# Hypergraph counts kept as 16-bit whole numbers, with the features as TensorE's weights and the counts streamed in two halves

### Which function is being tuned?

```python
def hyper(x, node_idx, edge_idx, W1, W2):          # node_idx = src, edge_idx = dst
    D = segment_sum(ones, node_idx, 3125)          # degrees
    B = segment_sum(ones, edge_idx, 6250)
    D_inv, B_inv = where(D > 0, 1 / D, 0), where(B > 0, 1 / B, 0)
    def conv(x, W):
        xt = x @ W                                 # 3125 x 64
        e = B_inv[:, None] * segment_sum(xt[node_idx], edge_idx, 6250)
        return D_inv[:, None] * segment_sum(e[edge_idx], node_idx, 3125)
    return conv(relu(conv(x, W1)), W2)

x = layernorm(x + tag(x, src, dst, edge_weight))
x = layernorm(x + relational(x, src, dst, edge_type))
x = layernorm(x + hyper(x, src, dst, ...))
x = layernorm(x + message_passing(x, edge_attr, src, dst))
```

### Which lines change?

The two count matrices are stored as unsigned 16-bit numbers, and the staging for them has four buffers instead of two. In the hypergraph passes whole rows of blocks (128 x 3200) are loaded as 16-bit into a ring of five and turned to fp32 in a ring of three: in the first pass by ScalarE alone, with row sums taken on the way, in the other three the first 1664 columns by ScalarE and the last 1536 by VectorE. TensorE loads 64 columns of features as weights and streams the counts, the two halves in turn, into PSUM partitions 0 to 63 and 64 to 127. The sums are then transposed, so they are copied to SBUF and turned back by 25 matmuls against the identity. The degrees come from row sums that ScalarE takes beside its copies, no longer from a column of ones. Declarations of semaphores and small tiles are left out below.

```diff
+SBUFS = 4
+
+HALF = [(0, 13), (13, 25)]
+UR, FR = 5, 3
...
-        cnt_d = dram("cnt_d", (ROWS, ROWS))
-        cnt_s = dram("cnt_s", (ROWS, ROWS))
+        cnt_d = dram("cnt_d", (ROWS, ROWS), U16)
+        cnt_s = dram("cnt_s", (ROWS, ROWS), U16)
...
-        stage_c = at(3200, 4 * SECW).rearrange("p (m b c) -> p m b c", m=2, b=2)
+        stage_c = at(3200, SBUFS * SECW, U16).rearrange("p (m b c) -> p m b c", m=2, b=SBUFS)
...
+        u_ring = at(15000, UR * ROWS // 2, U16).rearrange("p (k c) -> p k c", k=UR)
+        f_ring = at(15000 + UR * ROWS // 2, FR * ROWS).rearrange("p (k c) -> p k c", k=FR)
+        accT = at(1600, HALF[0][1] * P)
...
-                    for k in range(ND, len(DENSE)):
-                        load_matrix(k, cnt_s if k % 2 == 0 else cnt_d)
+                    for r in range(4 * NB):
+                        matrix, b = cnt_d if r // NB % 2 else cnt_s, r % NB
+                        if r >= UR:
+                            for h in range(2):
+                                sp.wait_ge(half_made[h], r - UR + 1)
+                        sp.dma_start(u_ring[:, r % UR, :], matrix[b * P:(b + 1) * P, :]).then_inc(u_in[r % UR], 16)
...
-                        sp.wait_ge(c_copied, d * NS + hi)
-                        sp.dma_start(cnt_d[d * P:(d + 1) * P, c0:c1], stage_c[:, 0, u % 2, 0:c1 - c0])\
-                            .then_inc(c_stored[0][u % 2], 16)
+                        sp.wait_ge(c_copied, 2 * (d * NS + hi))
+                        sp.dma_start(cnt_d[d * P:(d + 1) * P, c0:c1], stage_c[:, 0, u % SBUFS, 0:c1 - c0])\
+                            .then_inc(c_stored[0][u % SBUFS], 16)
                         sp.dma_start(cnt_s.rearrange("(k p) c -> p k c", p=P)[:, c0 // P:c1 // P, d * P:(d + 1) * P],
-                                     stage_c[:, 1, u % 2, 0:c1 - c0].rearrange("p (k c) -> p k c", c=P))\
-                            .then_inc(c_stored[1][u % 2], 16)
+                                     stage_c[:, 1, u % SBUFS, 0:c1 - c0].rearrange("p (k c) -> p k c", c=P))\
+                            .then_inc(c_stored[1][u % SBUFS], 16)
...
+            def hyper_pass(n):
+
+                m, k = DENSE.index(n), n - 8
+                pe.wait_ge(hop_in, m + 1)
+                pe.wait_ge(acc_saved, n)
+                zero_acc(6)
+                for b in range(NB):
+                    r = k * NB + b
+                    for h in range(2):
+                        pe.wait_ge(half_made[h], r + 1)
+                    for q in range(4):
+                        for h in range(2):
+                            c0, c1 = (HALF[h][0] + 4 * q) * P, min(HALF[h][0] + 4 * q + 4, HALF[h][1]) * P
+                            if c0 < c1:
+                                last = nc.tensor.matmul(ps[h * F:(h + 1) * F, q * BANK:q * BANK + c1 - c0], agg[:, b, 0:F],
+                                                        f_ring[:, r % FR, c0:c1], start=False, stop=False,
+                                                        skip_group_check=True)
+                    last.then_inc(row_used, 1)
+                pe.wait_ge(row_used, (k + 1) * NB)
+                nc.tensor.matmul(ps[:, 0:1], zeros[:, 0:P], zeros[:, 0:1], start=False, stop=False,
+                                 skip_group_check=True).then_inc(sums_done, 1)
+                for h in range(2):
+                    pe.wait_ge(accT_out[h], k + 1)
+                for h in range(2):
+                    for b in range(*HALF[h]):
+                        c = (b - HALF[h][0]) * P
+                        last = nc.tensor.matmul(ps[:, 4 * BANK + b * F:4 * BANK + (b + 1) * F], accT[:, c:c + P],
+                                                ident[:, h * F:(h + 1) * F], start=True, stop=True, skip_group_check=True)
+                last.then_inc(acc_done, 1)
...
-            dense_pass(8, agg)
-            dense_pass(9, agg)
+            hyper_pass(8)
+            hyper_pass(9)
...
-                    if k % NS == lo and u >= 2:
+                    if k % NS == lo and u >= SBUFS:
                         for m in range(2):
-                            act.wait_ge(c_stored[m][u % 2], 16 * (u // 2))
+                            act.wait_ge(c_stored[m][u % SBUFS], 16 * (u // SBUFS))
                     o, c = (k % NS - lo) * SB, (4 + k % CRING) * BANK
-                    nc.scalar.copy(stage_c[:, :, u % 2, o:o + SB],
-                                   ps[:, c:c + BANK].rearrange("p (m c) -> p m c", m=2)).then_inc(c_copied, 1)
-                    act.wait_ge(c_copied, k + 1)
+                    nc.scalar.activation(stage_c[:, 0, u % SBUFS, o:o + SB], ps[:, c:c + SB], ACT.Copy,
+                                         accum_out=in_part[:, k:k + 1]).then_inc(c_copied, 1)
+                    nc.scalar.copy(stage_c[:, 1, u % SBUFS, o:o + SB], ps[:, c + SB:c + BANK]).then_inc(c_copied, 1)
+                    act.wait_ge(c_copied, 2 * (k + 1))
                     nc.scalar.copy(ps[:, c:c + BANK], zero_f[:, :]).then_inc(c_free, 1)
...
+            def to_floats(k):
+
+                for b in range(NB):
+                    r = k * NB + b
+                    act.wait_ge(u_in[r % UR], 16 * (r // UR + 1))
+                    if r >= FR:
+                        act.wait_ge(row_used, r - FR + 1)
+                    for h in range(2 if k == 0 else 1):
+                        c = slice(HALF[h][0] * P, HALF[h][1] * P)
+                        if k == 0:
+                            nc.scalar.activation(f_ring[:, r % FR, c], u_ring[:, r % UR, c], ACT.Copy,
+                                                 accum_out=out_part[:, b, h:h + 1]).then_inc(half_made[h], 1)
+                        else:
+                            nc.scalar.copy(f_ring[:, r % FR, c], u_ring[:, r % UR, c]).then_inc(half_made[h], 1)
+                act.wait_ge(sums_done, k + 1)
+                nc.scalar.copy(accT[:, 0:2 * BANK], ps[:, 0:2 * BANK]).then_inc(accT_out[0], 1)
...
             turn_out("hyper1")
+            to_floats(0)
+            to_floats(1)
             turn_out("hyper2")
+            to_floats(2)
+            to_floats(3)
...
-            def inverse_degree(k, counts):
-
-                step(v.tensor_copy(cnt[:, :], counts))
+            def inverse_degree(k):
+
                 v.tensor_scalar(has[:, :], cnt[:, :], 1.0, None, ALU.min)
...
-            v.memset(agg[:, :, F:F + 1], 1.0)
-            v.memset(agg[:, :, F + 1:HID], 0.0)
...
+            def second_halves(k):
+
+                if k:
+                    for b in range(NB):
+                        r = k * NB + b
+                        dve.wait_ge(u_in[r % UR], 16 * (r // UR + 1))
+                        if r >= FR:
+                            dve.wait_ge(row_used, r - FR + 1)
+                        c = slice(HALF[1][0] * P, HALF[1][1] * P)
+                        v.tensor_copy(f_ring[:, r % FR, c], u_ring[:, r % UR, c]).then_inc(half_made[1], 1)
+                dve.wait_ge(sums_done, k + 1)
+                v.tensor_copy(accT[:, 2 * BANK:HALF[0][1] * P], ps[:, 2 * BANK:HALF[0][1] * P]).then_inc(accT_out[1], 1)
+
+            def turned_back():
+                return ps[:, 4 * BANK:4 * BANK + NB * F].rearrange("p (b d) -> p b d", d=F)
+
             for k in range(2):
                 n = 8 + 2 * k
+                if k == 0:
+                    step(v.tensor_reduce(cnt[:, :], in_part.rearrange("p (b s) -> p b s", s=NS), AX.X, ALU.add))
+                    inverse_degree(0)
+                second_halves(2 * k)
                 dve.wait_ge(acc_done, n + 1)
-                if k == 0:
-                    inverse_degree(0, dense_sums(F, 1).rearrange("p b d -> p (b d)"))
-                v.tensor_tensor(agg[:, :, 0:F], dense_sums(), wide_of(inv[0][:, :]), ALU.mult).then_inc(acc_saved, 1)
+                v.tensor_tensor(agg[:, :, 0:F], turned_back(), wide_of(inv[0][:, :]), ALU.mult).then_inc(acc_saved, 1)
                 saved(n + 1)
                 signal(hop_in)
+                if k == 0:
+                    step(v.tensor_reduce(cnt[:, :], out_part, AX.X, ALU.add))
+                    inverse_degree(1)
+                second_halves(2 * k + 1)
                 dve.wait_ge(acc_done, n + 2)
-                if k == 0:
-                    inverse_degree(1, dense_sums(F, 1).rearrange("p b d -> p (b d)"))
-                v.tensor_tensor(h64[:, :, :], dense_sums(), wide_of(inv[1][:, :]), ALU.mult).then_inc(acc_saved, 1)
+                v.tensor_tensor(h64[:, :, :], turned_back(), wide_of(inv[1][:, :]), ALU.mult).then_inc(acc_saved, 1)
```

### Where does the old version spend its time?

How to read it: one execution, slowest core, us unless ns; L and a number is a source line. 1 busy time by engine, 2 the same in 40 slices (tenths; PEclk the granted TensorE clock), 3 DMA queues, 4 the chain that set the end, 5 groups by cost and what they waited for, 6 DMA issues and landing times.

```text
span 5271.6 us, 85083 instructions
## 1 busy us (share of the span) xinstructions
PE 4112.9 (78%) x25054; PEld 3561.7 (68%) x25069; DVE 1373.6 (26%) x4679; ACT 863.2 (16%) x1322; POOL 2446.3 (46%) x2482
## 2 busy tenths in 40 slices
PE   5400296999999899777767668799998899979996
PEld 5400175799799589555554446589898788868886
DVE  7400296700000100344424334300001222222222
ACT  3200057000000000013442650000000111111111
POOL 1777787871000000177763767600000677737774
PEclk8555599999799599655555555589899555555555
DMA  3300035399387198323453541268687222222222
GB/s 129 66 2 2 19 143 209 121 312 299 111 278 241 40 315 285 132 51 101 119 129 109 169 146 26 38 216 279 223 281 235 56 52 52 50 36 52 52 52 32
DMA packets 496727, 693.11 MB, mean 131 GB/s; under 512 B 188415, under 2 KB 283026, under 8 KB 490994
## 3 DMA queue, kind: packets, MB, share of 16 engines
q1 hardware_dynamic: 415762, 595.27, 35.4%
q0 software_dynamic: 79712, 82.19, 7.8%
q10 hardware_dynamic: 1152, 14.48, 0.7%
HBM read 522.88 MB, written 168.80 MB: 131 GB/s over the span
## 4 chain that ended last, share of the span: by engine, by line
PE 43%; POOL 33%; issue 12%; ACT 5%; DVE 4%; DMA 2%; ACTq 1%; POOLq 0%; DVEq 0%; SPq 0%
PE ps L737 26%; POOL arena L603 26%; POOL records_p L561 7%; PE ps L699 5%; PE ps L867 3%; ACT arena L1047 2%; PE ps L858 1%; PE ps L776 1%; ACT ps L1050 1%; PE ps L871 1%; PE ps L925 1%; PE ps L898 1%; ACT arena L1074 1%; DVE arena L1173 1%; ACT arena L1028 1%
## 5 line engine op out<-in xcount | busy, mean ns | idle before, releaser
L603 POOL DMA_INDIRECT arena<-table,arena x1664 | 1585.3, 953 | 1311.5 <-DMA table<-arena 775.9
L737 PEld LDWEIGHTS ps<-arena 128*128 128x128 f32 x12500 | 1412.2, 193 | 18.3 <-DMA arena<-adj 9.9
L737 PE MATMUL ps<-arena 128*128 x12500 | 1413.0, 277 | 13.2 <-DMA arena<-adj 13.0
L756 PE MATMUL ps<-arena 128*128 128x64 f32 x3328 | 790.3, 426 | 231.3 <-ACT arena L1092 115.3
L756 PEld LDWEIGHTS ps<-arena 128*128 128x128 f32 x3328 | 733.2, 329 | 315.5 <-issue 303.4
L699 PE MATMUL ps<-arena 128*128 128x256 f32 x1456 | 341.8, 391 | 466.7 <-ACT ps L1017 418.1
L699 PEld LDWEIGHTS ps<-arena 128*128 128x128 f32 x1456 | 276.6, 194 | 532.9 <-issue 496.5
L582 POOL DMA_INDIRECT records_d<-arena,slot_d x391 | 466.3, 1193 | 121.1 <-issue 117.9
L592 POOL DMA_DIRECT2D table<-arena x10 | 5.5, 552 | 1101.3 <-DVE arena L1493 1008.0
L561 POOL DMA_INDIRECT records_p<-arena,slot_p x391 | 380.4, 973 | 233.9 <-issue 122.9
L776 PE MATMUL ps<-arena 128*128 128x256 bf16 x728 | 285.3, 392 | 181.5 <-ACT ps L1050 101.7
(11 more groups left out here) (242 smaller groups left out, 2726.3 us busy)
## 6 DMA issues: line engine op xcount, KB each, us to landing
arena<-adj SPq DMA_DIRECT2D x750, 320.0 KB, 3.4
arena<-cnt_s SPq DMA_DIRECT2D x250, 320.0 KB, 3.4
arena<-cnt_d SPq DMA_DIRECT2D x250, 320.0 KB, 3.4
adj<-arena SPq DMA_DIRECT2D x25, 1600.0 KB
arena<-table,arena POOLq DMA_INDIRECT x1664
arena<-records_d SPq DMA_DIRECT2D x104, 256.0 KB, 3.1
cnt_d<-arena SPq DMA_DIRECT2D x50, 384.0 KB, 2.5
cnt_s<-arena SPq DMA_DIRECT2D x50, 384.0 KB
```

The source lines that it names most:

```text
L603: nc.gpsimd.indirect_dma_start(out=msg_ring[:, s, j * F:(j + 1) * F], out_offset=None, in_=tables[n], in_offset=bass.IndirectOffsetOnAxis( ...
L737: last = nc.tensor.matmul(ps[:, c:c + P], adj_ring[:, j, k * P:(k + 1) * P], of[:, bass.ds(b, 1), :].rearrange("p a d -> p (a d)"), start= ...
L756: last = nc.tensor.matmul(ps[:, bass.ds(c, d)], sel_ring[:, s, j, :], rhs, start=False, stop=False, skip_group_check=True)
```

### How fast was the old version?

| | before |
|---|---|
| three timed runs, median | 5272.93 us |
| the profiled execution, own time / span | 5273.65 / 5271.6 us |
| TensorE matmul busy | 4112.9 us (78%) |
| GpSimd busy | 2446.3 us (46%) |
| VectorE busy | 1373.6 us (26%) |
| ScalarE busy | 863.2 us (16%) |
| HBM read / written | 522.88 / 168.80 MB |
| mean granted TensorE clock | 0.679 of 2.4 GHz |

### What happened to the run time?

Run time went down by 4.3%.

| | before | after |
|---|---|---|
| timed runs, median | 5271.88 us (four runs, 5268.5 to 5274.84) | 5043.41 us (5034.86 to 5047.82) |
| ratio, with its 95% interval | | 0.9565 [0.9548, 0.9581] |
| the profiled execution, own span | 5271.6 us | 5033.1 us |
| start of pass 8 to end of pass 11's sums | 3458.8 to 4062.1 us | 3465.1 to 3825.6 us |
| the rest, behind it | 1209.5 us | 1207.5 us |

The kernel is 4.35% faster. All of it comes from the hypergraph layer: 603.3 us became 360.6. The stretch ahead of it ends 6 us later than before, the stretch behind it takes 2 us less.

A forecast was written before the change was run, and what follows sets the result against it. TensorE was taken to bound each hypergraph pass. Passes of 140.5 us becoming 87 once and 82 three times save 229 us; the split count copy loses some 30 to 45 us, little regained: 5080 us, range 5030 to 5170.

The forecast's parts named there:

- TensorE bounds each of the four hypergraph passes, and the same columns go through it after the change: Hypergraph passes: TensorE is the bound at about 140.5 us a pass; 3200 columns per block row, one after another, stay 140 us.
- The two halves run side by side: Hypergraph matmuls: both halves overlap, so the longer one, 1664 columns, sets the row at 2.9 us, 73 us a pass.
- Half the bytes in half the time keep the transfer rate where it was, 280 GB/s: Hypergraph loads: 819 KB a row in 2.9 us, 280 GB/s, against 289 GB/s before the change.
- The first pass is ScalarE's at 3.1 us a row, the others TensorE's at 2.9: Hypergraph rows: ScalarE sets the first pass, 78 us; in the others VectorE takes a half and TensorE needs 73 us.
- The sum for the passes with their tails: Four hypergraph passes: 140.5 us each becomes 87 once and 82 three times, 229 us saved.
- the tail, 9 us predicted: End of each hypergraph pass: copying the sums and 50 short matmul instructions to turn them back add about 9 us.
- The split count copy costs 30 to 45 us: Relational passes: ScalarE's count copy becomes two, perhaps 0.3 us more per pair, on about 149 copies in the chain.
- Little of it regained by deeper store buffers: Count stores ahead of the hypergraph passes: deeper buffers win back little of the 30 to 45 us lost.
- The way to a slower kernel: Hypergraph passes: halves do not overlap, four passes of 149 us plus the ScalarE loss, about 5340 us; chance of slower 0.12.

### Why was the prediction right, and where its sum was off?

The prediction was 5080 us (5030 to 5170); the kernel took 5043.4. The direction and the main mechanism were right, two terms of the sum were mis-sized, both to the pessimistic side.

- "TensorE bounds each of the four hypergraph passes, and the same columns go through it after the change": right. Before, a pass of matmuls took 140 us at the full clock, with TensorE busy for 138.85 of 140 us. With both halves forced onto the same columns of the array, all else as in the changed kernel, it still took 135 us a pass and the kernel 5294.9 us.
- "The two halves run side by side": right, and this is the main cause of the measured outcome. The halves write partitions 0 to 63 and 64 to 127, thus use different columns of the array, and a pass takes 71 to 72 us, the time of the longer half alone (83,200 columns at 0.846 ns are 70.4 us). The difference to the kernel with both halves on the same columns is 251 us, more than the whole gain of 229, since that kernel pays for the tails and the split copy without the overlap. Page "TensorEngine Tiling (Array Packing)" of the Trainium skill states under "Key Properties" that tiles work in parallel; 135.3 us against 70.5, 1.92x, agrees with the factor of up to 2 under "Theoretical Speedup".
- "Half the bytes in half the time keep the transfer rate where it was, 280 GB/s": right, it was 271 to 303. It names what the 16-bit counts are for, but not their worth: with fp32 counts and the column halves alone the kernel took 5124.4 us. The loads then bound the passes, at 426 GB/s and 96 us a pass. So of the 229 us, 148 come with the column halves alone and 81 need the 16-bit counts as well: by the traces 72 us within the four passes and 16 ahead of them, less what single executions scatter.
- "The first pass is ScalarE's at 3.1 us a row, the others TensorE's at 2.9": right; 3.04 and 2.83 us. The sum for the passes with their tails was 87 + 3 x 82 = 333 us, and 322.9 were measured. Some of that is the tail, 9 us predicted: with the engine at the full clock it took 7 us in passes 10 and 11, and about 10 in passes 8 and 9, where the granted clock fell to 0.65 and 0.62.
- "The split count copy costs 30 to 45 us": this step failed, in both of its factors. The extra time per pair was put at 0.3 us and is 0.15: 0.77 us from the start of the copying to the start of the zeroing, 0.62 with one copy, 49 us for the 325 pairs. And the copy's share of the chain of waits (149 copies of 325) was taken as the share of added time that stays on the chain. With a single copy in its place (the row sums left out) the kernel took 5032.0 us, 11 less, and pass 8 began 12 us earlier, a quarter of the 49 us; the rest went into ScalarE's idle time.
- "Little of it regained by deeper store buffers": right for the buffers, since two instead of four took 5038.8 us, no measurable difference. But something was regained: pass 8 began 6 us later than before the change, not 12. What gave this back is the 16-bit counts. With the split copy and two buffers, pass 8 began at 3481.3 us with fp32 counts, 22.5 us later than before, and at 3467.1 with 16-bit counts. The prediction's sum has no term for that. That it works through the stores is argued from ScalarE's waits for them, 12.8 against 5.5 us.
- The way to a slower kernel, no overlap at 149 us a pass and 5340 us: it did not happen. Forced, it came out at 146 us a pass with its tail and 5294.9 us: 12 us less than 4 x 149 from the passes, most of the rest from the copy of the counts, the same mis-sizing.

Where the time went, by the two profiled executions: 5271.6 - 241.0 (four passes with tails) - 1.7 (between them) + 6.2 (ahead of them) - 2.0 (behind them) = 5033.1 us. The profiled execution was the fastest of four; the median lies 8.6 us above it in a spread of 13 us. A part of that spread may lie in the tails, whose same 50 instructions took 5.8 us at the full clock and up to 9.9 below it: an execution with four slow tails instead of two would be 7 to 8 us longer, an estimate from these times. No trace of a slower execution of this kernel shows it.

### What carries over to other kernels?

Where the features are 64 wide and the matrix is the large operand, make the features the weights and stream the matrix in two halves to partitions 0 to 63 and 64 to 127: the columns to stream stay the same, and two matmuls run at a time. Check what the doubled appetite does to the transfers, since the wait moves there as soon as the compute is out of the way. An engine's share of the chain of waits is not the share of an added cost that will stay on the path: look at its idle time in that stretch, and at what it waits for, first. And take the cost of an instruction from one start to the next in the timeline, since the busy times of instructions that overlap add up to too much: here to 0.94 us a pair where 0.77 passed.

### What did the runs show of the hardware?

- Two matmul streams on different column halves need not be interleaved. In runs of 8 and 6 instructions (one row's halves) the order made no difference, 5036.7 us; in runs of 16 and 12 instructions a pair of rows took 8.06 us instead of 5.7, the kernel 5169.9 us. In passes 9 to 11 of both traces a matmul on idle columns started ahead of up to three earlier matmul instructions and never of more.
- Loads of whole rows (128 x 12.8 KB, fp32) reached 426 GB/s from HBM, with the transfer engines' share at 1.01; the 289 GB/s before were set by TensorE's demand.
- Turning 16-bit whole numbers to fp32 took VectorE 961 ns for 1536 columns, 0.63 ns a column, and ScalarE 1580 ns for 1664, 0.95 ns a column. The instruction that reads ScalarE's running sum shows as 187 ns, but it overlaps its neighbours: in the first pass a row with two copies and two readings took 3.04 us, which is the 1575 and 1467 ns of the copies alone.
- The tail of a pass, 50 short instructions behind a gap of about 1.1 us in the matmuls, ran in 8.5 and 8.9 us in passes 8 and 9 (granted clock 0.65 and 0.62 over the windows) and in 5.8 us in passes 10 and 11 (1.00). It does not go with the pass: with two staging buffers the tails of passes 8 and 9 took 5.8 us and those of 10 and 11 took 9.4 and 9.7, and with the single copy all four took 9.5 to 9.9. Why the clock fell in the one case and not in the other stays open.
